# A chunked attention, RNN, LSTM and expert network on one core: who forms the low part, when an input is projected, and extra products on TensorE

### What does this kernel compute?

```python
x = x + attention(x, cond)      # 16 heads of 64; each token sees cond and its 3 neighbours; four-way softmax
h = cond                        # plain recurrence, 256 steps, batch 4
for t in range(256): h = tanh(x[:, t] @ Wx + b + h @ Wh); x1[:, t] = x[:, t] + h
h, c = cond, 0                  # LSTM, 256 steps, batch 4
for t in range(256):
    i, f, o, g = split(x1[:, t] @ Wx4 + b4 + h @ Wh4)
    c = sigmoid(f) * c + sigmoid(i) * tanh(g); h = sigmoid(o) * tanh(c); x2[:, t] = x1[:, t] + h
out = x2 + shared(x2) + sum(w[e] * mask[e] * expert[e](x2) for e in range(4))   # 128 -> 512 -> gelu -> 128
# w: the two best of four gates, from means of x2 over all tokens
```

### What does the change do?

The low part of the plain recurrence's state is formed by VectorE right after the LSTM's low part, instead of by GpSimd, wherever the LSTM runs too. The projection of the recurrence's input is issued at the end of slots 9 and 25 instead of inside slots 10 and 26. In slot 0 the two expert units go ahead of the attention work. In iterations 6 and 7 the expert units are dealt two to each of slots 0 to 9 and one to each of slots 10 to 29. In slots 17 to 31 of iterations 1 to 5 one to three extra fp16 products (128x128 weights, 512 columns) are issued at the end of the slot; they write a bank of PSUM whose content nobody reads.

```diff
--- before.py
+++ after.py
@@ -118,6 +118,10 @@
 COMBINE_SLOT = 6
 
 
+BUSY = {17: 2, 18: 3, 19: 3, 20: 3, 21: 3, 22: 3, 23: 3, 24: 2, 25: 2, 26: 1, 27: 2, 28: 1, 29: 1, 30: 1, 31: 1}
+LAST_BUSY_IN_Q = 19
+
+
 W1, W2 = "w1", "w2"
 
 
@@ -136,11 +140,14 @@
 
 BESIDE_LSTM = Experts([(layer, n) for layer in (W1, W2) for n in range(NET)],
                       [2] * 10 + [2, 2] + [3] * 5 + [1] + [0] * 14)
+BESIDE_LAST = Experts([(layer, n) for layer in (W1, W2) for n in range(NET)], [2] * 10 + [1] * 20 + [0] * 2)
 ALONE = Experts([(W1, 0), (W1, 1), (W2, 0), (W1, 2), (W2, 1), (W1, 3), (W2, 2), (W1, 4), (W2, 3), (W2, 4)], [4] * 10)
 
 
 def experts_of(i):
-    return ALONE if isinstance(i, int) and i == NCHUNK else BESIDE_LSTM
+    if isinstance(i, int) and i >= NCHUNK - 2:
+        return ALONE if i == NCHUNK else BESIDE_LAST
+    return BESIDE_LSTM
 
 
 
@@ -620,6 +627,14 @@
                 pe.matmul(y_ps(c, n), fw2_s[:, n, hb, :], gel[:, n % NHID, hb, :], start=(hb == 0),
                           stop=(hb == HB - 1)).then_inc(y_done, 1)
 
+            def keep_busy(c, s, n):
+
+                queries = s <= LAST_BUSY_IN_Q
+                pe.wait_ge(y_ready, NET * c + (NET - 1 if queries else NET))
+                for k in range(n):
+                    pe.matmul((q_bank if queries else y_bank)[:, :], wl_parts[:, 0, 0:P], wl_parts[:, 0, :], start=True, stop=True,
+                              skip_group_check=True)
+
             def gate_logits():
 
                 pe.wait_ge(gate_prod_ready, 1)
@@ -639,13 +654,11 @@
                     if do_lstm:
                         lstm(i, s)
                     r = rec_step(i, s) if do_rec else None
-                    k = block_of(i, XWR_SLOTS, s) if do_rec else None
-                    if k is not None:
-                        if isinstance(k, int) and k == 0:
-                            pe.wait_ge(rec_weights, 1)
-                        rec_input(k, k_half(k, XWR_SLOTS, s))
                     if r is not None:
                         recurrence(r, s)
+                    if do_experts and s == 0:
+                        for layer, n, hb in experts.units(s):
+                            hidden(i - 1, n, hb)
                     if do_attn:
                         if 0 <= s - key_slot < CB:
                             project_kq(i + 2, s - key_slot)
@@ -669,11 +682,18 @@
                         if 0 <= s - out_slot < CB:
                             project_out(i + 2, s - out_slot)
                     if do_experts:
-                        for layer, n, hb in experts.units(s):
+                        for layer, n, hb in experts.units(s) if s else []:
                             (hidden if layer is W1 else expert_out)(i - 1, n, hb)
                         if last_one and s == LOGIT_SLOT:
                             gate_logits()
+                        if do_attn and s in BUSY:
+                            keep_busy(i - 1, s, BUSY[s])
                     if do_rec:
+                        k = block_of(i, XWR_SLOTS, s + 1)
+                        if k is not None:
+                            if isinstance(k, int) and k == 0:
+                                pe.wait_ge(rec_weights, 1)
+                            rec_input(k, k_half(k, XWR_SLOTS, s + 1))
                         for gate in range(4):
                             k = block_of(i, XWL_SLOTS, s - gate)
                             if k is not None:
@@ -784,7 +807,9 @@
                             keep_turned(i + 2)
                     if do_experts:
                         for layer, n, hb in experts.units(s):
-                            if layer is W1:
+                            if layer is W1 and do_attn and s == 0:
+                                pass
+                            elif layer is W1:
                                 hidden(i - 1, n, hb)
                             elif hb == HB - 1:
                                 expert_out(i - 1, n)
@@ -847,7 +872,7 @@
                 key_slot, prod_slot, score_slot, softmax_slot, spread_slot, apply_slot, out_slot = attention_slots(i)
                 for s in range(STEPS):
                     r = rec_step(i, s) if do_rec else None
-                    if r is not None:
+                    if r is not None and not do_lstm:
                         pool.wait_ge(r_full_ready, r + 1)
                         ring = ring_of(r, s)
                         pool.tensor_tensor(r_lo[:], r_full[:, ring, :], r_hi[:], ALU.subtract).then_inc(r_lo_ready, 1)
@@ -865,7 +890,7 @@
                         if 0 <= s - sum_slot < CB:
                             add_terms(i + 2, s - sum_slot)
                     if do_experts:
-                        if s == BASE_SLOT and experts is BESIDE_LSTM:
+                        if s == BASE_SLOT and experts is not ALONE:
                             add_base(i - 1)
                     if do_lstm and s in X2_SLOTS:
                         keep_x2(i, X2_SLOTS[s])
@@ -1188,6 +1213,11 @@
                 for s in range(STEPS):
                     if do_lstm:
                         lstm(i, s)
+                        r = rec_step(i, s)
+                        if r is not None:
+                            dve.wait_ge(r_full_ready, r + 1)
+                            ring = ring_of(r, s)
+                            dve.tensor_tensor(r_lo[:], r_full[:, ring, :], r_hi[:], ALU.subtract).then_inc(r_lo_ready, 1)
                         if s in X2_SLOTS:
                             residual2(i, X2_SLOTS[s])
                     if do_attn:
```

### Where does the old version spend its time?

The page is one execution under the profiler, slowest core; times in us unless marked ns, Lnnn a source line. Parts: engine busy times, 40 slices in busy tenths (PEclk is TensorE's granted clock), DMA queues, the critical chain, the costliest instruction groups (busy, mean ns, idle before and its releaser), DMA issues.

```text
span 555.5 us, 16534 instructions
## 1 busy us (share of the span) xinstructions
PE 439.2 (79%) x5723; PEld 381.5 (69%) x5723; DVE 311.4 (56%) x1733; ACT 225.2 (41%) x1319; POOL 187.8 (34%) x499
## 2 busy tenths in 40 slices
PE   5738689859995999599959996899689955995392
PEld 5437378658884888488848884888578954894282
DVE  2876136466646664666466656665574444444427
ACT  1302214322753275326532653265426432642242
POOL 0606664416351634263416351625162111100000
PEclk9857555555896589657975896579755565556557
DMA  7710000000000000000000000000000000000001
GB/s 228 217 32 0 2 2 2 1 4 2 1 4 1 2 4 3 2 2 0 0 0 0 0 0 0 0 3 2 1 3 2 1 2 2 2 2 2 0 1 38
DMA packets 8136, 7.90 MB, mean 14 GB/s; under 512 B 1831, under 2 KB 6572, under 8 KB 8076
## 3 DMA queue, kind: packets, MB, share of 16 engines
q1 hardware_dynamic: 8076, 7.13, 4.3%
HBM read 6.61 MB, written 0.52 MB: 13 GB/s over the span
## 4 chain that ended last, share of the span: by engine, by line
PE 51%; DVE 23%; ACT 11%; issue 8%; POOL 6%; DMA 1%; POOLq 0%; SPq 0%; DVEq 0%; ACTq 0%
PE gates_bank L575 9%; PE gates_bank L579 5%; DVE cell L1088 5%; PE h_bank L606 5%; DVE cell_prod L1085 4%; ACT cell_bank L773 4%; ACT cell L760 4%; DVE h_hi L1092 4%; PE q_bank L620 3%; PE k_bank L543 3%; PE k_bank L481 3%; PE y_bank L606 3%; PE y_bank L620 3%; PE k_bank L503 3%; PE gates_bank L559 2%
## 5 line engine op out<-in xcount | busy, mean ns | idle before, releaser
L575 PE MATMUL gates_bank<-h_hi,wl_parts 128*128 128x4 f16 x2040 | 94.2, 168 | 67.9 <-DVE h_hi L1092 65.3
L575 PEld LDWEIGHTS gates_bank<-h_hi,wl_parts 128*128 128x128 f16 x2040 | 82.0, 105 | 95.1 <-DVE h_hi L1092 92.4
L853 POOL TENSOR_TENSOR r_lo<-r_full,r_hi 128x4 f16<-128x4 f32 x256 | 51.9, 203 | 238.7 <-ACT r_full L749 235.9
L1085 DVE SCALAR_TENSOR_TENSOR cell_prod<-cell 128x8 f32<-128x8 f32 x256 | 44.1, 172 | 107.1 <-ACT cell L760 102.0
L760 ACT ACTIVATE cell<-gates_bank 128x16 f32<-128x16 f32 x256 | 47.3, 185 | 137.5 <-PE gates_bank L579 130.4
L773 ACT ACTIVATE cell_bank<-cell 128x4 f32<-128x4 f32 x256 | 45.4, 177 | 82.2 <-DVE cell L1088 82.1
L1092 DVE SCALAR_TENSOR_TENSOR h_hi<-cell,cell_bank 128x4 f16<-128x4 f32 x256 | 40.4, 158 | 64.4 <-ACT cell_bank L773 64.4
L804 POOL TENSOR_TENSOR prod<-q_s,kd_s 128x384 f32<-128x384 f32 x64 | 64.2, 1006 | 26.6 <-ACT q_s L701 14.1
L579 PE MATMUL gates_bank<-h_lo,wl_parts 128*128 128x4 f16 x1020 | 65.6, 169 | 0.0
L748 ACT ACTIVATE r_hi<-rec_bank 128x4 f16<-128x4 f32 x256 | 44.6, 174 | 26.1 <-PE rec_bank L594 23.2
L1088 DVE SCALAR_TENSOR_TENSOR cell<-cell_prod 128x4 f32<-128x4 f32 x256 | 47.5, 186 | 8.7
(11 more groups left out here) (199 smaller groups left out, 877.1 us busy)
## 6 DMA issues: line engine op xcount, KB each, us to landing
fw_s<-in_fw SPq DMA_DIRECT2D x10, 256.0 KB
x_in<-in_xT SPq DMA_DIRECT2D x1, 512.0 KB, 3.6
wk_s<-in_wk SPq DMA_DIRECT2D x1, 512.0 KB, 4.4
wv_s<-in_wv SPq DMA_DIRECT2D x1, 512.0 KB, 5.9
wq_s<-in_wq SPq DMA_DIRECT2D x1, 512.0 KB, 5.9
wo_s<-in_wo SPq DMA_DIRECT2D x1, 512.0 KB, 6.2
out_y<-acc SPq DMA_DIRECT2D x1, 448.0 KB, 3.3
spread_f<-in_spread SPq DMA_DIRECT2D x6, 64.0 KB, 3.9
```

The costliest lines, as they stand in the source:

```text
L575: pe.matmul(gates_ps[half][:, gate, col, :], wl_parts[:, part, gate * P:(gate + 1) * P], h_hi[:], start=False, stop=False, skip_group_chec ...
L853: pool.tensor_tensor(r_lo[:], r_full[:, ring, :], r_hi[:], ALU.subtract).then_inc(r_lo_ready, 1)
L1085: dve.scalar_tensor_tensor(cell_prod[:], cell[:, 0:2, :], 1.0, cell[:, 3:5, :], ALU.add, ALU.mult).then_inc(cell_prod_ready, 1)
```

### How long did it take before?

| | before |
|---|---|
| median of three runs | 557.81 us |
| profiled execution, its time / its span | 557.26 / 555.5 us |
| TensorE products busy | 439.2 us (79%) |
| VectorE / ScalarE / GpSimd busy | 311.4 / 225.2 / 187.8 us |
| granted TensorE clock, mean (1 is 2.4 GHz) | 0.669 |
| 210 to 220 us: products busy, clock | 9.90 of 10 us, 1.00 |
| 430 to 440 us: products busy, clock | 10.00 of 10 us, 0.50 |
| 224 to 251.5 us: high parts of the LSTM state formed, clock | 16, 0.53 |
| 475 to 503 us: high parts of the LSTM state formed, clock | 16, 0.52 |

### What was predicted before the run?

The prediction took 256 successive LSTM steps, each a chain from TensorE over ScalarE and VectorE back, as the bound. Extra products (14 us) and flat deal (3 us) gave 557.8 - 17 = 540.8 us, predicted as 541, range 530 to 552 us.

### Did it help?

New time over old: 1.0225, so slower.

The changed kernel takes 569.95 us in the median of four runs (568.43 to 571.46), beside 557.43 us before. The ratio is 1.0225, with a 95% interval of 1.0187 to 1.0263: it is slower, clear of the noise, though the interval leaves open whether by 2% or more. The profiled execution took 571.32 us, with a span of 569.5 us and a mean granted clock of 0.741.

What follows compares the result with a forecast made beforehand.

Steps and rivals of the forecast that it cites:

- The earlier input projection and the low part off GpSimd are worth little, since neither ends the chain: Both edits worth little, as neither ends the LSTM step chain from TensorE over ScalarE and VectorE back to TensorE; no size given.
- 0.4 us per iteration taken off for VectorE's extra operation: Iterations 1 to 5: about 0.4 us deducted for VectorE's added operation per slot ahead of attention work and fill ending late.
- The extra products hold the clock into the next iteration, and the first slots of the next iteration take 1.9 us less: Full clock held through slots 17 to 31 and beyond; next iteration's slots 0 and 1 gain 1.2 and 0.7 us.
- the 3.2 us per iteration: Iterations 1 to 5: 1.3 us in slots 17 to 31 plus 1.2 and 0.7 us in slots 0 and 1, before deductions.
- Slots 17 to 31 give back 1.3 us per iteration at full clock: Iterations 1 to 5, slots 17 to 31: 15 slots at 0.09 us gained, since TensorE doesn't keep up at half clock.
- the 1.61 us that the prediction took for an unhindered one: Time of one LSTM slot in which TensorE keeps up, used as the yardstick for the gains at full clock.
- 14 us were forecast for the extra products in five iterations: Iterations 1 to 5: 2.8 us gained in each after deductions, 14 us in all, from the extra products holding the clock.
- The flat deal, 3 us: Expert units dealt evenly in iterations 6 and 7: near 0.05 us gained for each of 64 slots, 3 us.
- The strongest way to the other side, 570 us, by extra products at half clock: Clock still halves; fill delays LSTM products in full slots, 0.2 us for each of 75 slots; chance of slower 0.11.

### Why was the prediction wrong?

The forecast was 541 us, faster; measured are 569.95 us, slower, by a ratio of 1.0225 (interval 1.0187 to 1.0263).

**The main cause** is the low part of the plain recurrence on VectorE. With that alone put back on GpSimd, the kernel took 549.73 us, so it costs 20.2 us. It does so in two ways.

First, in slots 4 to 11 VectorE's operation reads two SBUF tensors while GpSimd runs a product of 1.0 us, and it lasts until that product ends: 0.40 to 0.78 us in all but three of the 48 low parts of iterations 0 to 5, instead of 0.16. In those three (slot 10 of iterations 2 to 4, 0.16 us each) the low part had started 0.04 us ahead of the product. The formation of keys and values waits behind it on VectorE, TensorE's next key projection behind those, and the next LSTM products behind that and the expert units. The five iterations with all work lost 6.4 us in the steps from slot 4 to 9 alone. With the state read from PSUM in these eight slots, so that one SBUF input is left, the same operation took at most 164 ns and the kernel took 555.9 us: 14 us less. The Trainium skill, SBUF — State Buffer, section "Who interferes with whom", states this rule: "A DVE instruction with two SBUF inputs contends with a GpSimd instruction that reads SBUF", and one with at most one SBUF input, outside the two-port modes, does not. The trace agrees on both sides: 0.72 us beside 0.16 us for the LSTM's low part, which has one input in PSUM, during the same product.

Second, with the longer loop body (300 instructions instead of 246) VectorE stands still for 2.71 and 2.65 us at the loop's two jumps back, and the LSTM steps across them take 4.40 and 4.35 us instead of 1.76 and 1.72. Whether this also keeps the clock low afterwards isn't shown: the first slots of an iteration run slowly at half clock in kernels without the stall as well. With eight low parts moved to GpSimd in slots 13 to 20, where it has no such products, the stall went and the kernel took 561.5 us, 8.5 us less, though the 0.65 us waits stayed. The Trainium skill, Runtime: NRT & Kernel Launch, section "Instruction fetch mechanics", says that a taken branch whose target has left the small window of fetched instructions has to wait for its transfer. The trace agrees as far as it reaches: one queue of instruction transfers, VectorE's as inferred from this alone, has 35 packets with the stall and 26 or 27 without, and VectorE waits for nothing else that the trace shows. That the wait is such a transfer is thus argued and not shown. Whether the length of the body or where it lies in the program decides between 290 and 300 instructions was not tried.

The two together account for the loss: with both gone, by moving the low parts of slots 4 to 11 to GpSimd, the kernel took 549.17 us, 20.8 us less than the change; the single effects are 14.0 and 8.5 us. By the ratios to the kernel before, run on the same chip each time, the three are 20.7, 15.4 and 9.9 us. So the single effects add up to somewhat more than both together, and only their rough sizes are shown.

Point by point:

- *"The earlier input projection and the low part off GpSimd are worth little, since neither ends the chain"*, with 0.4 us per iteration taken off for VectorE's extra operation. This is the step that failed. It asked whether the operation ends the chain, and didn't ask what GpSimd runs at that moment or what the operation adds to VectorE's loop. The code held a hint: GpSimd's products wait for the new LSTM cell, so they start only behind VectorE's two cell operations, which also read two SBUF tensors. Measured: a cost of 20.2 us in place of at most 2.
- *The extra products hold the clock into the next iteration, and the first slots of the next iteration take 1.9 us less.* Half wrong. The mean granted clock rose from 0.669 to 0.741, and slots 17 to 25 ran at full clock. But it fell to half before the iteration ended in iterations 1 to 4, so the first slots of the next iteration, on which 1.9 of the 3.2 us per iteration rested, stayed slow, at up to 2.8 us each. Why it fell there stays open. Where it held through such a turn, once, in the kernel with one input in PSUM, the steps from slot 31 to slot 4 took 8.53 us instead of 9.77, a gain of 1.2 us and not 1.9.
- *Slots 17 to 31 give back 1.3 us per iteration at full clock, since TensorE is busy for 9.23 of 10 us there at half clock.* Mis-sized: that busy time is from a row that covers slots 26 to 31 only. From 225 to 235 us, in slots 17 to 22, it was busy for 4.74 of 10 us at half clock. So slots 17 to 25 had hardly anything to give back: 74.96 us before and 74.48 us after, over five iterations. At full clock they took 15.07 us in each of iterations 2 to 4, 1.67 us a slot, and not the 1.61 us that the prediction took for an unhindered one. In all, 14 us were forecast for the extra products in five iterations. With the low part on GpSimd they gained 3.4 us (553.1 to 549.7 us), and beside the low part on VectorE nothing that stands out of the noise (569.4 us without them, 569.95 with them).
- *The flat deal, 3 us.* Right in kind and somewhat too small, as far as it can be told from the earlier projection, which was not tried apart: iterations 6 and 7 went from 107.6 to 103.3 us with the low part on GpSimd, and to 102.2 us in the change. Without the extra products and with the low part on GpSimd, the kernel took 553.1 us, 5 us less than before (ratio 0.9899).
- *The strongest way to the other side, 570 us, by extra products at half clock.* The time is nearly the measured one, but its reason is not. Extra products do run at half clock in the last slots (those five steps went from 43.4 to 45.2 us in sum), yet without any extra product the kernel still takes 569.4 us.

### What carries over to other kernels?

Before an operation with two SBUF inputs is moved to VectorE, look at what GpSimd runs in that stretch: it costs what is left of GpSimd's operation, and so does all that stands behind it in VectorE's queue. Put one input into PSUM, or move it only in the slots in which no long GpSimd operation runs beside it; here 24 of 32 slots could move at no loss. Check the turns of a loop too when its body grows, and price filler for the clock by the slots that lack TensorE time, not by the stretch whose clock digit is low.

### What was not expected of the hardware?

- Eight operations per iteration on 4 columns each, lengthened by some 0.5 us, cost 14 us, while 155 extra products of 512 columns cost nothing that stands out of the noise.
- A jump back in VectorE's queue cost 2.6 to 2.9 us with a loop body of 300 instructions and nothing visible with 290, 284 or 246. Which wait this is, and why the limit lies there, is open.
- The clock was granted at half in stretches in which TensorE's products were busy for 10.00 of 10 us (250 to 260 us with the low part on GpSimd), and in full where they were busy for 8.83. What decides it within these slots stays open.
